# Four graph layers in one pipelined kernel: the last gate from a DVE degree in [n, d], the attention's row score from a diagonal times ones, and new orders on every engine

### What does this kernel compute?

```python
# layer 0: 8 heads; tanh(A * (Xc Xp^T)) Xp, relu        layer 1: two hypergraph convolutions with a layernorm between
def _L2(X, A, Wv, bv, aw, ab, Wk, bk):                  # layer 2
    Xw = X @ Wv + bv
    sj = Xw @ aw[:d, 0]
    si = Xw @ aw[d:, 0]
    e = leaky_relu(sj[:, None, :] + si[:, :, None] + ab[0], 0.2)
    alpha = A * exp(e)
    T = alpha / (sum(alpha, -1) + 1e-12)
    return relu(X @ Wk[0] + (T @ X) @ Wk[1] + (T @ T @ X) @ Wk[2] + sum(bk))
def _L3(x, adj, Wqk, bqk, Wl, bl, Wr, Wd, bd):          # layer 3, "the third" counted from 0
    deg = sum(adj, axis=-1, keepdims=True)
    gate = sigmoid(deg * Wd[:, 0] + bd)
    xg = x * gate
    QK = sigmoid(xg @ Wqk.T + bqk)
    s = (QK @ QK^T) / 16 * adj
    attn = s / (sum(s, -1) + 1e-6)
    return relu((attn @ xg) @ Wl.T + bl + xg @ Wr.T)
for L in layers: x = layernorm(x + L(x, adj))
```

### What was edited?

The computation stays the same. What changes:

- The degree: SP loads the adjacency also as it is stored (`adj_n`, [n, m], over the weights `wts1` that are no longer needed), DVE sums its rows (`deg`, [n, 1]), and DVE makes the gate's argument deg * Wd + bd in [n, d] for both graphs (`gate_arg`, over `wts0`). ACT takes one tanh of 128x512. DVE multiplies gate and x3 in [n, d]; PE turns the product (`xgT`, in place of `xT3`); ACT rounds it from PSUM and DVE, in place of POOL, takes the rest from PSUM. PE's product `deg` is gone, and adjT[3]'s load waits for `scores` alone.
- The row score: column 257 of y0, zero before, holds si's weight vector. DVE splits the 128x2 scores into two parts, POOL multiplies the identity with each (`diag_hi`, `diag_lo`, 128x256 each), and two products of ones with these diagonals make si in every row. The six products with `ui` are gone.
- One stage more (`STAGES = 7`), other stage numbers, other banks, and another order of the steps on SP, POOL, ACT, DVE and PE. The first loads are w0, v0 and xt; w1 follows later.

PE's turn after the change, in order: xp, y12_0, xpT, zT, y12_1, si, y1, xcT, conv, prop, layer 0's scores, xgT, hop1_0, hop1_1, pxT, qkT, hop2, rz_0, rz_1, hid_0, xT2, gram, hid_1, headsT, y0_0, y0_1, mix_0, heads, mix_1.

DVE's: xp_read, mix read, edge_r, res3, stats1, mv0, zT_lo_0, sj, inc_b, zT_lo_1, stats3, mv1, y1 read 0, xg, y1 read 1, e_exp, edge_w, inc, alpha, mask 0 and 1, xg_lo, mv3, row sums, hop1 read, deg_m, mask 2, pxT_lo, hop2 read, deg_r, res2, mask 3, stats2, edge_n, res1, node_r, mv2, hid 0, xT2_lo, scores, hid 1, deg, edge_m, hid stats, hid_mv, gate_arg, si_hi, res0, si_lo, attention sums, stats0. ACT's begins with tanh_1, xT2_hi, hid_relu_0, xT0_hi, hid_relu_1, headsT and y0 reads, gate, z, zT_hi, and ends with xcT, prop, xg_hi, pxT_hi, qk_tanh, normalise 3, tanh_0, normalise 1, rz reads. POOL's: rstd2, xT0_lo, hid_rstd, the diagonals, rstd0, x1_rest, y0_bias, rstd1, rstd3, qk, r_bias.

The diff, cut to its core (the moved steps are in the lists above):

```diff
-STAGES = 6
+STAGES = 7
-        ui_f = sb("ui_f", [P, NC, P])
-        ui_hi, ui_lo = sb("ui_hi", [P, NC, P], F32R), sb("ui_lo", [P, NC, P], F32R)
+        ones_r = sb("ones_r", [P, P], F32R)
+        si_hi, si_lo = sb("si_hi", [P, G], F32R), sb("si_lo", [P, G])
+        diag_hi, diag_lo = sb("diag_hi", [P, G, P], F32R), sb("diag_lo", [P, G, P], F32R)
+        bl_bc, hwd_bc, hbd_bc = vec3[:, 0:D], vec3[:, D:2 * D], vec3[:, 2 * D:]
+        adj_n = wts1[:, 0:G * P].rearrange("p (g n) -> p g n", g=G)
+        deg = sb("deg", [P, G])
+        gate_arg = wts0[:, 0:G * D].rearrange("p (g d) -> p g d", g=G)
...
SP
-                    await_on_sp("scores", p[3])
-                    await_on_sp("deg", p[3])
-                    sp.dma_start(adjT[3], ...)
+                if on[4]:
+                    await_on_sp("deg", p[4])
+                    sp.dma_start(adj_n[:, :, :], pair_at(adj, (t.i - 4) * (G * P * P))).then_inc(sem("adj_n_loaded"), 16)
+                if on[5]:
+                    await_on_sp("scores", p[5])
+                    sp.dma_start(adjT[3], ...)
...
POOL
-                    wait(pool, "xg_hi", n[4])
-                    pool.tensor_tensor(xg_lo[:, :, :, :], xg[:, :, :, :], value(xg_hi[:, :, :, :]), ALU.subtract)
+                    wait(pool, "si", p[4])
+                    wait(pool, "si_col", n[4])
+                    units = ident[:, :].unsqueeze(1).to_broadcast([P, G, P])
+                    pool.tensor_tensor(diag_hi[:, :, :], units, value(si_hi[:, :]).unsqueeze(2).to_broadcast([P, G, P]),
+                                       ALU.mult)
+                    pool.tensor_tensor(diag_lo[:, :, :], units, si_lo[:, :].unsqueeze(2).to_broadcast([P, G, P]),
+                                       ALU.mult).then_inc(sem("si_diag"), 1)
...
ACT
-                    for c in range(NC):
-                        last = act.activation(gate[:, c, :, :], ps("deg")[:, 0:G * P],
-                                              ACT.Tanh, scale=hwd[:, c:c + 1], bias=hbd[:, c:c + 1])
+                    wait(act, "gate_arg", n[5])
+                    act.activation(gate[:, :, :], gate_arg[:, :, :], ACT.Tanh).then_inc(sem("gate"), 1)
-                    hi(xg_hi[:, :, :, :], xg[:, :, :, :], "xg_hi")
+                    wait(act, "xgT", n[5])
+                    hi(xg_hi[:, :, :, :], ps("xgT"), "xg_hi")
...
DVE
-                    dve.scalar_tensor_tensor(out=xg, in0=gate, scalar=1.0, in1=ps("xT3"), op0=ALU.add, op1=ALU.mult)
+                    dve.scalar_tensor_tensor(out=xg[:, :, :], in0=gate[:, :, :], scalar=1.0, in1=xs[3][:, :, :],
+                                             op0=ALU.add, op1=ALU.mult).then_inc(sem("xg"), 1)
+                    lo(xg_lo, ps("xgT"), value(xg_hi), "xg_lo")
+                    wait(dve, "adj_n_loaded", n[4], 16)
+                    dve.tensor_reduce(deg[:, :], adj_n[:, :, :], AX.X, ALU.add).then_inc(sem("deg"), 1)
+                    for g in range(G):
+                        last = dve.scalar_tensor_tensor(out=gate_arg[:, g, :], in0=hwd_bc[:, :], scalar=deg[:, g:g + 1],
+                                                        in1=hbd_bc[:, :], op0=ALU.mult, op1=ALU.add)
+                    last.then_inc(sem("gate_arg"), 1)
+                    dve.tensor_tensor(si_hi[:, :], y0[:, :, D + 1], ones[:, 0:G], ALU.mult).then_inc(sem("si_hi"), 1)
+                    dve.tensor_tensor(si_lo[:, :], y0[:, :, D + 1], value(si_hi[:, :]), ALU.subtract) \
+                        .then_inc(sem("si_col"), 1)
...
PE
-                    pe.matmul(ps("deg")[:, 0:G * P], ones[:, :], adjT[3][:, :, :], start=True, stop=True)
-                    split_product(ps("si")[:, 0:G * P], [(ui_hi[:, c, :], ui_lo[:, c, :]) for c in range(NC)],
-                                  [(xT2_hi[:, c, :, :], xT2_lo[:, c, :, :]) for c in range(NC)], "si")
-                    turned("xT3", xs[3], t)
+                    wait(pe, "si_diag", n[4])
+                    claim("si", t)
+                    pe.matmul(ps("si")[:, 0:G * P], ones_r[:, :], diag_hi[:, :, :], start=True, stop=False)
+                    pe.matmul(ps("si")[:, 0:G * P], ones_r[:, :], diag_lo[:, :, :], start=False, stop=True)
+                    wait(pe, "xg", n[5])
+                    turned("xgT", xg, t)
```

More of the change, by code:

```diff
@@ L21 @@
 LAYERS = 4
-STAGES = 6
+STAGES = 7
 LN_EPS = 1e-5
-W0, W1, W2, W3 = NC * D + NC * P, NC * HID + NK * D + 2 * NK, 4 * NC * D, NC * D + 2 * NC * D + 3 * NC
-V0, V1, V2, V3 = D, HID + D, D + 2 * D + 3 * D + 1, D
+W0, W1, W2, W3 = NC * D + NC * P, NC * HID + NK * D + 2 * NK, 4 * NC * D, NC * D + 2 * NC * D + NC
+V0, V1, V2, V3 = D, HID + D, D + 2 * D + 3 * D + 1, 3 * D
 BANKS = 8
 TENANTS = [
[3 rows of a table removed]
[L35 to L38, removed]
[3 rows of a table removed]
+    ("xp", 3, 0, "xp_read"), ("y12_0", 4, 4, "y12_read_0"), ("xpT", 6, 0, "xpT_read"), ("zT_0", 2, 2, "zT_lo_0"),
+    ("zT_1", 3, 2, "zT_lo_1"), ("y12_1", 1, 4, "y12_read_1"), ("si", 7, 4, "e_both"), ("y1_0", 5, 2, "y1_read_0"),
+    ("y1_1", 4, 2, "y1_read_1"), ("xcT", 2, 0, "xcT_read"), ("conv", 0, 2, "res1"), ("prop", 3, 1, "prop_read"),
[7 rows of a table added]
 ]
@@ L410, in turn @@
                 n, p, on = t.n, t.p, t.on
-                if on[4]:
-                    wait(act, "gram", p[4])
-                    wait(act, "qkT", n[4])
-                    for c in range(NC):
[L415 to L420, removed]
-                    act.activation(wk12_hi[:, :, :].rearrange("p c (a d) -> p c a d", a=2), wk_f[:, :, 1:3, :], ACT.Copy) \
-                        .then_inc(sem("wk12_hi"), 1)
                 if t.first(0):
@@ L473, in turn @@
+                if t.first(1):
                     act.wait_ge(sem("w_1"), 32)
@@ new lines, in turn @@
+                if on[5]:
+                    wait(dve, "qkT", p[5])
+                    wait(dve, "rz_1", p[5])
+                    wait(dve, "xg_hi", n[5])
+                    lo(xg_lo[:, :, :, :].rearrange("p c g n -> p (c g n)"), ps("xgT"),
+                       value(xg_hi[:, :, :, :]).rearrange("p c g n -> p (c g n)"), "xg_lo")
+                if on[6]:
+                    aggregate(3, n[6], p[6])
+                if on[4]:
+                    wait(dve, "hop2_read", p[4])
+                    wait(dve, "hop1_1", n[4])
@@ L1167, in turn @@
                     hid_of(0, t)
+                if on[3]:
+                    wait(pe, "x2", n[3])
+                    turned("xT2", xs[2], t)
+                if on[5]:
+                    wait(pe, "qk", n[5])
+                    claim("gram", t)
+                    for g in range(G):
+                        for c in range(NC):
+                            last = pe.matmul(ps("gram")[:, g * P:(g + 1) * P], qk[:, c, g, :], qk[:, c, g, :],
+                                             start=c == 0, stop=c == NC - 1)
+                    last.then_inc(sem("gram"), 1)
@@ new lines, in turn @@
+                if on[3]:
+                    if t.first(3):
+                        pe.wait_ge(sem("wk0_lo"), 1)
+                    wait(pe, "xT2_lo", n[3])
+                    y0_of(0, t)
+                if t.first(1):
+                    pe.wait_ge(sem("beta_bc"), 1)
+                    claim_once("y1_0", t)
+                    for k in range(NK):
+                        last = pe.matmul(ps("y1_0")[:, 0:D], beta_bc[:, k, :], w2_raw[:, k, :], start=k == 0, stop=k == NK - 1)
+                    last.then_inc(sem("beta_turned"), 1)
@@ new lines, in turn @@
+                if on[3]:
+                    wait(pe, "xT2_lo", n[3])
+                    y0_of(1, t)
+                if on[5]:
+                    if t.first(5):
+                        pe.wait_ge(sem("consts"), 1)
+                    mix_of(0, t, n[5])
+                if on[0]:
+                    wait(pe, "headsT_read", n[0])
+                    claim("heads", t)
+                    for g in range(G):
+                        for c in range(NC):
+                            at = g * D + c * P
+                            last = pe.transpose(ps("heads")[:, at:at + P], headsT[:, c, g, :], ident[:, :])
+                    last.then_inc(sem("heads"), 1)
```

1024 lines of the change are left out of this document (495 added, 529 removed), and 13 rows, old and new, of the table TENANTS.

### What does the profiler show before the change?

How to read it: one execution, slowest core, us unless ns; L and a number is a source line. 1 busy time by engine, 2 the same in 40 slices (tenths; PEclk the granted TensorE clock), 3 DMA queues, 4 the chain that set the end, 5 groups by cost and what they waited for, 6 DMA issues and landing times. The chain is left out here.

```text
span 1949.7 us, 50577 instructions
## 1 busy us (share of the span) xinstructions
PE 1867.5 (96%) x14856; PEld 1618.6 (83%) x14856; DVE 1468.7 (75%) x4126; ACT 1271.0 (65%) x2449; POOL 868.6 (45%) x1679
## 2 busy tenths in 40 slices
PE   4899999999999999999999999999999999999985
PEld 3688888888888888888888888888888888888874
DVE  5687787787787787787787787787787787777763
ACT  4567667667667667667667667667667667667653
POOL 2344444444444444444444444444444444444442
PEclk9999999999999999999999999999999999999997
DMA  3111111111111111111111111111111111111100
GB/s 138 39 34 43 54 38 43 54 38 42 54 39 42 54 39 42 54 43 38 54 44 37 54 45 35 54 46 35 54 46 35 54 48 33 54 49 32 48 23 19
DMA packets 82072, 88.93 MB, mean 46 GB/s; under 512 B 7297, under 2 KB 73089, under 8 KB 81793
## 3 DMA queue, kind: packets, MB, share of 16 engines
q1 hardware_dynamic: 82048, 88.64, 14.9%
HBM read 71.84 MB, written 16.78 MB: 45 GB/s over the span
## 5 line engine op out<-in xcount | busy, mean ns | idle before, releaser
L405 ACT ACTIVATE x<-res,shift,rstd 128x256 f32<-128x256 f32 x512 | 277.3, 589 | 147.9 <-POOL shift L316 147.1
L308 POOL TENSOR_TENSOR var_eps<-mean_var,eps 128x2 f32<-128x2 f32 x192 | 37.8, 197 | 385.9 <-DVE mean_var L614 385.9
L606 DVE BATCH_NORM_STATS2 stats<-res 128x6 f32<-128x256 f32 x512 | 192.8, 419 | 8.8
L313 POOL TENSOR_TENSOR rstd<-var_eps,minus_half 128x2 f32<-128x2 f32 x256 | 177.6, 694 | 20.0
L374 POOL TENSOR_SCALAR vec<-vec 128x512 f32<-128x512 f32 x64 | 61.0, 953 | 272.8 <-ACT vec L415 272.8
L935 PE MATMUL psum<-wk_hi,xT_hi 128*128 128x258 f32 (+1 forms) x512 | 178.8, 349 | 0.0
L935 PE MATMUL psum<-wk_hi,xT_lo 128*128 128x258 f32 (+1 forms) x512 | 173.8, 339 | 0.0
L935 PE MATMUL psum<-wk_lo,xT_hi 128*128 128x258 f32 (+1 forms) x512 | 173.6, 339 | 0.0
L622 DVE TENSOR_TENSOR masked<-psum,adjT 128x512 f32<-128x512 f32 x256 | 163.6, 681 | 4.1 <-PE psum L1001 4.0
L935 PE MATMUL psum<-w_hi,zT_hi 128*128 128x256 f32 x512 | 150.1, 293 | 2.0 <-DVE zT_lo L601 2.0
L441 ACT ACTIVATE headsT<-psum 128x512 f32<-128x512 f32 x64 | 38.3, 598 | 164.1 <-PE psum L1072 164.1
(11 more groups left out here) (179 smaller groups left out, 6286.2 us busy)
## 6 DMA issues: line engine op xcount, KB each, us to landing
adjT<-in_adj_t SPq DMA_DIRECT2D x256, 128.0 KB, 2.3
xt_in<-in_xt SPq DMA_DIRECT2D x64, 256.0 KB, 2.7
x<-in_x SPq DMA_DIRECT2D x64, 256.0 KB, 2.8
out<-x SPq DMA_DIRECT2D x64, 256.0 KB, 2.3
wts<-in_w SPq DMA_DIRECT2D x1, 1028.0 KB, 5.0
wts<-in_w SPq DMA_DIRECT2D x1, 1024.0 KB, 10.8
wts<-in_w SPq DMA_DIRECT2D x1, 771.0 KB, 8.5
vec<-in_v SPq DMA_DIRECT2D x1, 768.5 KB, 12.0
```

The lines of the kernel that those rows point to most:

```text
L308: pool.tensor_tensor(var_eps[k][:, :], mean_var[k][:, :, 1], (eps_quarter if k == 1 else eps)[:, :], ALU.add)
L313: pool.tensor_tensor(rstd[k][:, :], var_eps[k][:, :], minus_half[:, :], ALU.pow) \
L405: last = act.activation(xs[k + 1][:, g, :], res[k][:, g, :], ACT.Identity, scale=rstd[k][:, g:g + 1], bias=shift[k][:, g:g + 1])
L606: last = dve.bn_stats(stats[k][:, g, :], res[k][:, g, :])
```

### What were the times without the change?

| | us |
|---|---|
| median of 3 runs (lowest, highest) | 1951.11 (1948.83, 1952.07) |
| the profiled execution's own time | 1951.64 |
| its span, first to last instruction | 1949.7 |

### Did it help?

Faster: a run takes 3.9% less time than it did.

The kernel after takes 1874.2 us (median; 1869.1 to 1875.9), the kernel before 1950.7 in the same runs: a ratio of 0.9605, interval 0.9587 to 0.9622. The forecast was 1871 us with a range of 1836 to 1928; its ratio of 1.043 is before over after, which was measured at 1.041. The profiled execution took 1869.1 us, the shortest of the four; its span, from the first to the last instruction, is 1867.3.

The account below looks back on a forecast made before the run. PE's instruction list was taken to bound each turn: 29.20 - 0.48 - 0.44 - 0.40 - 0.37 + 0.25 + 0.20 = 27.96 us. 64 turns plus 80 of ramps gave a 1869.4 span, forecast 1871 us, range 1836 to 1928.

Parts of the forecast that it names:

- Both old gaps: PE waits, hop1_1 for ACT's y12 read (0.40 us a turn) and hop2 for DVE's hop1 read (0.37): both go.
- Both late handovers: In PE's new order qkT comes 0.1 us late behind xg_lo, and hop2 another 0.05 to 0.15; together 0.25.
- the changes between plain float32 and fp32r: On PE each such change costs 0.1 us; six such blocks in place of four add 0.2 a turn.
- The ramps: Fill and drain, the span beside 64 turns: 80 us forecast, near the 80.9 before, with bounds of 68 and 98.
- The chain of one pair hardly changes: Reason for 80 us of ramps: a pair passes the same chain of operations, cut into more and shorter pieces.
- The upper bound, 98: Ramps at most: 12.98 us of start stay, the other 68 grow as steps between PE's stages, five for four.
- A turn is as long as PE's list: PE's instruction list sets the 29.20 us turn; an edit is worth what it takes from it, 64 times.
- That costs nothing while DVE's waits fit into 3.0 us: DVE gains 2.3 us a turn, 24.9 of 27.96 busy; each us of waits beyond 3.0 is 64 us of time.
- Rival 2: DVE becomes the bound: all 6.55 us of idle stay, 31.45 a turn, 2095 us; decides from 4.3 idle; chance 0.07.
- Rival 3: DVE and POOL block each other at xg and two gate_arg, 0.09 to 0.94 us each; 1919 us; chance 0.05.
- Rival 1: The order leaks: 0.77 us of old gaps return at tight places such as xgT to qkT; 1926 us; chance 0.17.
- rival 4: Nothing gained: a chain through four engines keeps the turn near 29.1 us; 1949 us; chance 0.03.

Follow-up runs that it names:

- the run with the row sums behind e_exp: Kernel after with two more DVE row sums of 128x512, results unused, behind e_exp where DVE waits for prop: 1871.1 us, ratio 0.9583 to before.
- the shorter list of PE: Kernel after with four products of y12 (rounded rests times rounded weights) left out on PE: 1873.2 us, ratio 0.9601 to before.
- the POOL step moved away: Kernel after with POOL's y0 plus bias moved behind the third variance's step, not beside DVE's gate times x3: 1870.3 us, ratio 0.9581 to before.

### Why was the prediction right, and where not?

The time came 3 us from the forecast and within its range. The reasons were right in part, and that the sum came so near is partly luck.

*The turn: 27.96 forecast, 27.76 measured.* Split by the kernel with the new order and the old products (28.60): the products took 0.84 off, forecast 0.48 + 0.44 = 0.92; si's two products are 0.23, as forecast from the six of the same width, and the plain product cost 0.38, not its block of 0.44. The order took 0.60 off, forecast 0.40 + 0.37 - 0.25 - 0.20 = 0.32. Both old gaps went: hop1 is 0.88 for 1.26, and hop2 no longer waits. Both late handovers came: qkT's with 0.97 - 0.81 = 0.16 at pxT (forecast 0.1), hop2's with 0.75 - 0.67 = 0.08, the difference of its block to the run with the row sums behind e_exp (forecast 0.05 to 0.15). The term that was mis-sized is that of the changes between plain float32 and fp32r, forecast 0.20: 29.20 - 0.38 - 0.37 + 0.16 + 0.08 leaves 28.69 with nothing for them, and 28.60 was measured. The rows show why. The last mix block and the first two products of xp in after:

```profile
1035.92 0.60 PE L990 MATMUL psum<-rz,scores 128*128 128x257 f32 x2
1036.17 0.47 PE L969 MATMUL psum<-wp_hi,xT_hi 128*128 128x256 f32 x1
1036.48 0.28 PE L969 MATMUL psum<-wp_lo,xT_hi 128*128 128x256 f32 x1
```

The first fp32r product takes 0.31, 0.19 more than the others, but the plain block ahead of it takes 0.25, where half of mix is 0.43: together 0.56, about what 0.43 and 0.12 give without a change of type. The prediction read the 0.1 at y0's start as a price and didn't look at the block ahead.

*The ramps: 80 forecast, 90.7 measured.* This term was too low by 11 us and made up for the turn's 64 x 0.20 = 13 on the other side; that is the luck in the sum. The profiled execution is the shortest one: the spans of the other three are 1871.8 to 1874.2, which with the same turn would leave 95 to 98. The start did get shorter:

```profile
9.13 0.55 PE L969 MATMUL psum<-wp_hi,xT_hi 128*128 128x256 f32 x1 [9.13 <-POOL xT_lo L347]
```

3.9 us earlier than before, not 6.5. Even so PE's idle time in fill and drain grew from (133.50 - 99.41) + (122.70 - 96.06) = 60.7 us to (190.50 - 150.93) + (122.30 - 94.17) = 67.7. What grew are waits at handovers in turns that lack part of their stages. The largest of PE's in fill, beside the start, and the largest in drain of after:

```profile
PE psum L969 <- DVE pxT_lo L605: 5.3, 3, 1.8
PE psum L969 <- DVE zT_lo L605: 4.6, 5, 1.2
PE psum L1035 <- ACT xcT L545: 4.2, 3, 1.7
...
PE psum L978 <- DVE aw_prod L745: 8.5, 3, 4.7
```

"The chain of one pair hardly changes" was the failing step: with a stage more, more turns run partly filled, and in them a product that is cover for another stage's handover is missing. The upper bound, 98, was made of that thought; the kernel with the old products has no smaller remainder, 1924.9 - 64 x 28.60 = 94.5, so the products are not its cause. No run took the added stage without the order, so its share of the 10 us is argued, not shown.

*What bounds.* "A turn is as long as PE's list, and an edit is worth what it takes from that list, 64 times" is what fell. In the kernel before, 0.48 us off the list gave next to nothing; in after, 0.93 gave nothing. The profile of before had shown 96% for PE and one gap, and I read it as one bound; there were two of nearly the same length, the list and the chain through DVE, and only a change of both, shorter products and an order that gives each handover its cover again, brings the sum. The change was of that kind, so the sum held.

*DVE: 24.9 busy forecast, 25.68 measured.* gate_arg (469 ns, forecast 0.48) and deg (409, forecast 0.41) came as priced. "That costs nothing while DVE's waits fit into 3.0 us" was the wrong test: what counts is the room on the way from prop to zT_lo, 0.1 us and at most 0.15. Rival 2 (DVE becomes the bound) was much nearer than its 0.07, not at 4.3 us of idle time but at one place; the turn came to rest where the two bounds meet.

*Rival 3, the block between DVE and POOL,* happened in its mechanism and not in its price. gate times x3 took 1550 ns, 0.86 over its free length, near the 0.94 of the upper end; gate_arg was not hit. Two small operations that the prediction hadn't looked at were. Their groups in before and in after:

```profile
L877 DVE SCALAR_TENSOR_TENSOR node_r<-prop,deg_r 128x2 f32<-128x2 f32 x64 | 10.3, 160 | 0.0
L713 DVE TENSOR_SCALAR edge_m<-edge_n 128x2 f32<-128x2 f32 x64 | 10.2, 160 | 0.0
```

```profile
L856 DVE SCALAR_TENSOR_TENSOR node_r<-prop,deg_r 128x2 f32<-128x2 f32 x64 | 69.9, 1092 | 2.2
L886 DVE TENSOR_SCALAR edge_m<-edge_n 128x2 f32<-128x2 f32 x64 | 43.8, 685 | 0.0
```

These 0.93 and 0.53 us lie on the stretch from inc_b to zT_lo, unlike gate times x3. With the shorter list of PE, moving POOL away from these two, in place of the one that I moved, is what should pay by this reading; that wasn't tried. Rival 1 (leaks) came at one of the places that it named, xgT to qkT, with 0.16 us, and rival 4 is out.

Of the ways to beat both kernels, the POOL step moved away is level with after (1870.3 against 1874.2, whose ratios' intervals, 0.9565 to 0.9598 and 0.9587 to 0.9622, overlap); nothing faster was found.

### What carries over to other kernels?

When one engine is at 96% and its list has few waits, check beside it whether each of its blocks starts right behind the other engine's step that it needs: a start as close behind a release as where the engine truly waits (here 0.05 us behind alpha, 0.14 to 0.17 behind the steps of after) is a sign of a second bound that no idle time shows, and a product ahead of it is cover, not cost. Take work from such a place only together with the chain that it covers; and judge room on an engine by place, from the wait that re-ties it to the bound, not by idle time over a turn. One edit at a time can then measure as nothing or as a loss (here 0.999, 1.001 and 1.016) where all together give 4%.

### What did the runs show of the hardware?

Two DVE operations of 128x2 elements that take 160 ns each took 1092 and 685 when a POOL operation had begun before them. DVE and POOL in one turn of after:

```profile
1002.10 1.17 DVE L856 SCALAR_TENSOR_TENSOR node_r<-prop,deg_r 128x2 f32<-128x2 f32 x1
...
1005.94 0.70 DVE L886 TENSOR_SCALAR edge_m<-edge_n 128x2 f32<-128x2 f32 x1
```

```profile
1001.98 1.28 POOL L404 TENSOR_TENSOR rz<-rz,vec 128x512 f32<-128x512 f32 x1 [3.28 <-ACT rz L595]
...
1005.33 1.29 POOL L347 TENSOR_TENSOR xT_lo<-xt_in,xT_hi 128x512 fp32r<-128x512 f32 x1 [0.42 <-ACT xT_hi L411]
```

Both DVE steps end with POOL's (1003.27 and 1003.26; 1006.64 and 1006.62). What they lost goes by what was left of POOL's operation and not by their own size: node_r 1.01 us with 1.16 left, edge_m 0.54 with 0.68. In the other order POOL loses: its var_eps behind gate times x3 takes 617 ns in after, and 200 in the kernel with the POOL step moved. node_r has two inputs in SBUF, edge_m one. The Trainium skill (SBUF — State Buffer, "Who interferes with whom") counts among the contenders an operation with two SBUF inputs and also the single-input tensor_scalar, which can enter a mode that uses the shared ports, and says that the order of issue, not the shape, decides who blocks; the trace agrees on all three. The same page lets tensor_reduce on this chip never contend; the row sum deg, at 409 ns with POOL's xT_lo running beside it from 1005.61, agrees as well.
